# Leftover tiles of a graph-attention kernel: four limits in place of a table, found on VectorE and TensorE

**Trace summary.** The page is one execution under the profiler, slowest core; times in us unless marked ns, Lnnn a source line. Parts: engine busy times, 40 slices in busy tenths (PEclk is TensorE's granted clock), DMA queues, the critical chain, the costliest instruction groups (busy, mean ns, idle before and its releaser), DMA issues.

```text
span 431.0 us, 5055 instructions
## 1 busy us (share of the span) xinstructions
PE 384.4 (89%) x1853; PEld 299.1 (69%) x1853; DVE 351.4 (82%) x416; ACT 261.8 (61%) x264; POOL 80.3 (19%) x164
## 2 busy tenths in 40 slices
PE   5990575199999999999999999999999999999994
PEld 1640353088888888877788888878777777777772
DVE  6940678898878867799988999989799959899745
ACT  2760164456555669788658686578646784678312
POOL 6699990100000000101011010101101010101000
PEclk9996586579999999999999999999999999999999
DMA  7977810510000000964555635453241345471303
GB/s 268 374 195 23 31 8 1 154 42 0 2 0 2 0 2 0 323 190 127 166 148 148 194 107 185 125 168 97 61 136 50 97 123 160 110 236 50 97 2 117
DMA packets 23883, 46.55 MB, mean 108 GB/s; under 512 B 1878, under 2 KB 2218, under 8 KB 23858
## 3 DMA queue, kind: packets, MB, share of 16 engines
q1 hardware_dynamic: 12770, 24.78, 21.9%
q0 software_dynamic: 11088, 21.44, 18.3%
HBM read 43.02 MB, written 2.56 MB: 106 GB/s over the span
## 4 chain that ended last, share of the span: by engine, by line
issue 39%; PE 35%; POOL 15%; DVE 5%; DMA 4%; DVEq 1%; ACT 0%; SPq 0%; POOLq 0%
PE PS L1072 16%; PE PS L1116 15%; POOL wh L482 4%; DMA xt<-in_xT 3%; PE PS L1055 3%; POOL left L402 2%; POOL here L464 2%; POOL tu L451 1%; DMA wh<-in_splT 1%; DVE xl L514 1%; PE PS L1082 1%; POOL wf L428 0%; DVE ex L632 0%; DVE scrap L604 0%; DVE v L704 0%
## 5 line engine op out<-in xcount | busy, mean ns | idle before, releaser
L1116 PE MATMUL PS<-wh,s 128*128 128x512 f32 (+1 forms) x720 | 226.0, 393 | 2.4 <-ACT s L889 1.2
L1116 PEld LDWEIGHTS PS<-wh,s 128*128 128x128 f32 (+1 forms) x720 | 133.4, 185 | 37.5 <-ACT s L889 4.8
L1116 PE MATMUL PS<-wl,s 128*128 128x512 f32 (+1 forms) x360 | 141.1, 392 | 0.0
L889 ACT ACTIVATE s<-v 128x1280 fp32r<-128x1280 f32 (+1 forms) x32 | 40.0, 1251 | 64.9 <-DVE v L704 64.9
L1116 PEld LDWEIGHTS PS<-wl,s 128*128 128x128 f32 (+1 forms) x360 | 66.8, 185 | 15.1
L482 POOL DMA_DIRECT2D wh<-in_splT x32 | 22.9, 716 | 279.4 <-PE PS L1116 170.0
L1020 PE MATMUL PS<-oh,still 128*128 128x320 bf16 (+37 forms) x257 | 32.7, 278 | 24.9 <-DVE still L505 24.9
L698 DVE SCALAR_TENSOR_TENSOR v<-v,v 128x1280 f32<-128x1280 f32 (+1 forms) x32 | 46.5, 1454 | 4.8 <-ACT v L875 4.8
L704 DVE SCALAR_TENSOR_TENSOR v<-v,v 128x1280 f32<-128x1280 f32 (+1 forms) x32 | 46.8, 1461 | 3.7 <-DVE v L700 0.5
L1020 PEld LDWEIGHTS PS<-oh,still 128*128 128x128 bf16 x257 | 22.0, 112 | 39.6 <-DVE oh L491 30.1
L700 DVE SCALAR_TENSOR_TENSOR v<-v,v 128x1280 f32<-128x1280 f32 (+1 forms) x32 | 46.5, 1454 | 0.0
(11 more groups left out here) (144 smaller groups left out, 399.2 us busy)
## 6 DMA issues: line engine op xcount, KB each, us to landing
wh<-in_splT POOLq DMA_DIRECT2D x32, 512.0 KB, 4.6
wring<-in_splT SPq DMA_DIRECT2D x21, 512.0 KB, 5.0
xt<-in_xT SPq DMA_DIRECT2D x1, 2500.0 KB, 11.7
xn<-in_x SPq DMA_DIRECT2D x1, 2304.0 KB
xh<-in_x POOLq DMA_DIRECT2D x1, 2304.0 KB, 12.9
out<-xr SPq DMA_DIRECT2D x9, 256.0 KB
wh<-in_baseT POOLq DMA_DIRECT2D x4, 512.0 KB, 5.1
wring<-in_baseT SPq DMA_DIRECT2D x3, 512.0 KB, 4.2
```

The lines of the kernel that those rows point to most:

```text
L889: e.activation(parts(sh, u), bufs(u)[0], ACT.Relu).then_inc(s_shi, 1)
L1116: m = e.matmul(PS[0:rows(w), w % 8, :], sx[:, ic, tl * 128:tl * 128 + rows(w)], wx[:, ic, :], start=first and n == 0, stop=last and n == 2)
```

**Old kernel.**

- median of 3 runs: 431.59 us (430.97 to 431.74)
- the profiled execution: 432.78 us
- its span: 431.0 us
- PE busy: 384.4 us (89%)
- DVE busy: 351.4 us (82%)
- ACT busy: 261.8 us (61%)
- POOL busy: 80.3 us (19%)
- mean granted clock of TensorE: 0.950
- POOL in the chain that ended last: 15%

**Task.**

```python
HW = h @ W
s = HW @ a[:OUT_F, 0]
t = HW @ a[OUT_F:, 0]
e = leaky_relu(s[row] + t[col], negative_slope=0.2)
m = segment_max(e, row, num_segments=N_NODES)
ex = exp(e - m[row])
den = segment_sum(ex, row, num_segments=N_NODES)
att = ex / den[row]
agg = segment_sum(att[:, None] * h[col], row, num_segments=N_NODES)
basis = _b_splines(agg, grid)              # 8 coefficients for each element
out = silu(agg) @ base_w.T + einsum('nip,oip->no', basis, spline_w)
result = layernorm(x + out)                # row = src, col = dst
```

**Change tried.** The table is replaced by four limits: first and last leftover tile, first and last block of 32 nodes. The loop does all tiles and all blocks between them (one turn, on a tile of padding, where no tile has an edge outside). VectorE finds the flags with two tiles of each of 84 partitions, TensorE transposes 8 rows of 84, VectorE takes the greatest, TensorE transposes 8 values and VectorE takes the greatest of the two halves; the steps are spread over the blocks. GpSimd only fills constants and issues transfers. `REACH` follows a parabola instead of steps of 5 (its sum over the 21 blocks goes from 2900 to 2936), the `left_key` steps go to ScalarE (a square) and VectorE, and `x_low` is done one block at a time at blocks 14 to 19 instead of 16 to 20.

```diff
-WHOLE = 1.5 * 2.0 ** 23
 TB = 8
 NB = NC // TB
 NV = NC - 1
+NOWHERE = 1255
 RB = 4
-MID, PER_TILE, PER_BATCH = 42, 75, 602
-REACH = [5 * (18, 22, 24, 26, 28, 30, 30, 32, 32, 32, 32)[min(b, NB - 1 - b)] for b in range(NB)]
+MID, PER_TILE, PER_BATCH = 45, 75, 602
+WIDE, NARROW = 158.0, 90.0
+STEP, HALFWAY = 75.25, (NC - 1) / 2
+def reach(t):
+    return WIDE - (WIDE - NARROW) * ((t - HALFWAY) / HALFWAY) ** 2
+REACH = [2 * math.ceil(max(reach(t) + 1 for t in range(TB * b, TB * b + TB)) / 2) for b in range(NB)]
...
-        WA_AT, WT_AT, ST_AT, SC_AT = (0, 1, 2, 3), 5, (7, 8, 9, 10), 11
-        ENDS_AT, LEAST_AT, SCAN_AT, SIZES_AT = 3, 10, 13, 17
-        X_LOW_AT = {16: 1, 17: 2, 18: 3, 19: 4, 20: 5}
-        TABLE = 29
+        WA_AT, WT_AT, ST_AT, SC_AT = (0, 1, 2, 3), 5, (7, 8, 9, 10), 13
+        ENDS_AT, MOST_AT, SIZES_AT = 5, 8, NB - 1
+        X_LOW_AT = {14: 0, 15: 1, 16: 2, 17: 3, 18: 4, 19: 5}
+        TABLE = 21
...
-            e.wait_ge(s_bits, 2)
-            e.wait_ge(s_setup, SETUP["reach"])
-            e.tensor_copy(left_place[:, :], ei[:, 1, :]).then_inc(s_left, 1)
-            e.tensor_copy(left_in[:, :], et[:, 0, :]).then_inc(s_left, 1)
...
-            e.wait_ge(s_ends_r, 1)
-            e.tensor_scalar(wf[:, :, 0:NC], ends[:, :, :], 1 / LW, (1 - LW) / (2 * LW), ALU.mult, ALU.add).then_inc(s_tab, 1)
-            for k in range(2):
-                e.wait_ge(s_tab, k + 1)
-                e.tensor_scalar(wf[:, :, 0:NC], wf[:, :, 0:NC], (WHOLE, -WHOLE)[k], None, ALU.add).then_inc(s_tab, 1)
...
-            e.wait_ge(s_least, 1)
-            e.tensor_scalar(tu[:, 2:3], tu[:, 0:1], -1.0, float(NC), ALU.mult, ALU.add).then_inc(s_tab, 1)
...
-            e.wait_ge(s_scan, 1)
-            e.tensor_tensor(here[:, 1, :], wf[:, 0, :], upto_rest[:, 0:NC + 1], ALU.subtract).then_inc(s_tab, 1)
-            e.wait_ge(s_tab, 23)
-            e.tensor_copy(r_rest[:, :, 0], here[:, 1, :]).then_inc(s_tab, 1)
-            for k in range(2):
-                e.tensor_copy(r_rest[:, :, 1 + k], upto_rest[:, k:k + NC + 1]).then_inc(s_tab, 1)
-            e.tensor_copy(r_size[:, 0:1], tu[:, 2:3]).then_inc(s_tab, 1)
-            e.tensor_copy(r_size[:, 1:2], tu[:, 4:5]).then_inc(s_tab, 1)
-            e.tensor_copy(r_size[:, 2:3], upto_rest[:, NC + 1:]).then_inc(s_tab, 1)
...
+            t = tile_of[0:NBLK, :]
+            e.wait_ge(s_setup, SETUP["tile"])
+            e.tensor_scalar(bend[0:NBLK, 0, :], t, -HALFWAY, None, ALU.add).then_inc(s_bound, 1)
+            e.tensor_scalar(bound[0:NBLK, 0, :], t, STEP, MID - 0.875, ALU.mult, ALU.add).then_inc(s_bound, 1)
...
             e.tensor_scalar(et[:, 1, :], ei[:, 0, :], 127, None, ALU.bitwise_and).then_inc(s_bits, 1)
+            e.wait_ge(s_bits, 1)
+            e.scalar_tensor_tensor(out=left_col[:, :], in0=ei[:, 1, :], scalar=float(NT), in1=et[:, 0, :],
+                                   op0=ALU.mult, op1=ALU.add).then_inc(s_col, 1)
             e.wait_ge(s_setup, SETUP["mid"])
-            e.wait_ge(s_bits, 1)
-            e.tensor_tensor(left_hi[:, :], et[:, 0, :], mid[:, :], ALU.subtract).then_inc(s_hc, 1)
-            e.wait_ge(s_hc, 1)
-            e.scalar_tensor_tensor(out=mk[:, :, :], in0=ei[:, 1, :].unsqueeze(2).broadcast_to([128, NCP, 2]),
-                                   scalar=float(NT), in1=left_hi[:, :].unsqueeze(2).broadcast_to([128, NCP, 2]),
-                                   op0=ALU.mult, op1=ALU.add).then_inc(s_mk, 1)
+            e.wait_ge(s_col, 1)
+            e.tensor_tensor(mk[:, :, :], left_col[:, :].unsqueeze(2).broadcast_to([128, NCP, 2]),
+                            mid[:, :].unsqueeze(2).broadcast_to([128, NCP, 2]), ALU.subtract).then_inc(s_mk, 1)
             e.wait_ge(s_mk, 1)
+            def least_and_most():
+                e.wait_ge(s_dn, 16)
+                e.tensor_reduce(mm[0:NBLK, 0, :], dn[0:NBLK, :, :], AX.X, ALU.min).then_inc(s_tab, 1)
+                e.tensor_reduce(mm[0:NBLK, 1, :], dn[0:NBLK, :, :], AX.X, ALU.max).then_inc(s_tab, 1)
+            def left_tiles():
+                e.wait_ge(s_tab, 2)
+                e.wait_ge(s_bound, 7)
+                for v in range(2):
+                    e.scalar_tensor_tensor(out=outside[0:NBLK, v, :], in0=mm[0:NBLK, v, :], scalar=float(NT),
+                                           in1=bound[0:NBLK, v, :], op0=ALU.mult, op1=(ALU.is_lt, ALU.is_gt)[v]
+                                           ).then_inc(s_tab, 1)
+                e.tensor_scalar(block_of[0:NBLK, :, :], mm[0:NBLK, :, :], 5, None, ALU.arith_shift_right
+                                ).then_inc(s_tab, 1)
+            def left_any():
+                e.wait_ge(s_tab, 4)
+                e.tensor_tensor(outside[0:NBLK, 2, :], outside[0:NBLK, 0, :], outside[0:NBLK, 1, :], ALU.max
+                                ).then_inc(s_tab, 1)
+            def left_ends():
+                f = outside[0:NBLK, 2, :]
+                e.wait_ge(s_tab, 6)
+                e.wait_ge(s_setup, SETUP["up"])
+                e.tensor_tensor(ends[0:NBLK, 0:2, :], way[0:NBLK, :, :], f.unsqueeze(1).broadcast_to([NBLK, 2, 2]),
+                                ALU.mult).then_inc(s_tab, 1)
+                e.scalar_tensor_tensor(out=ends[0:NBLK, 2, :], in0=block_of[0:NBLK, 0, :], scalar=float(LND), in1=f,
+                                       op0=ALU.subtract, op1=ALU.mult, reverse0=True).then_inc(s_tab, 1)
+                e.scalar_tensor_tensor(out=ends[0:NBLK, 3, :], in0=block_of[0:NBLK, 1, :], scalar=1.0, in1=f,
+                                       op0=ALU.add, op1=ALU.mult).then_inc(s_tab, 1)
+            def most_of_tiles():
+                e.wait_ge(s_rt, 1)
+                e.tensor_reduce(most[:, :], PS[0:8, 7, 128:128 + NBLK], AX.X, ALU.max).then_inc(s_tab, 1)
+            def most_of_halves():
+                e.wait_ge(s_rt, 2)
+                e.tensor_reduce(limit[:, 0, :], PS[0:1, 7, 256:264].rearrange("p (k j) -> p k j", j=2), AX.X, ALU.max
+                                ).then_inc(s_tab, 1)
+            def left_none():
+                e.wait_ge(s_tab, 11)
+                e.wait_ge(s_setup, SETUP["limits"])
+                e.tensor_tensor(limit[:, 4, :], limit[:, 0, :], limit[:, 1, :], ALU.mult).then_inc(s_tab, 1)
+                e.tensor_scalar(turns[:, 0:1], limit[:, 0, 0:1], 0.0, None, ALU.is_equal).then_inc(s_tab, 1)
+            def left_limits():
+                e.wait_ge(s_tab, 12)
+                e.tensor_tensor(limit[:, 4, :], limit[:, 4, :], limit[:, 2, :], ALU.add).then_inc(s_tab, 1)
+                e.wait_ge(s_tab, 14)
+                e.scalar_tensor_tensor(out=limit[:, 4, :], in0=limit[:, 3, :], scalar=turns[:, 0:1], in1=limit[:, 4, :],
+                                       op0=ALU.mult, op1=ALU.add).then_inc(s_tab, 1)
+            first_tile, first_block, after_block = (limit[:, 4, k:k + 1] for k in (0, 2, 3))
+            def left_numbers():
+                e.wait_ge(s_tab, 15)
+                e.tensor_copy(r_size[:, 0:4], limit[:, 4, :]).then_inc(s_tab, 1)
+                e.tensor_tensor(turns[:, 1:2], after_block, first_block, ALU.subtract).then_inc(s_tab, 1)
+            def left_table():
+                e.wait_ge(s_tab, 17)
+                e.scalar_tensor_tensor(out=r_size[:, 4:5], in0=limit[:, 4, 1:2], scalar=first_tile, in1=turns[:, 1:2],
+                                       op0=ALU.subtract, op1=ALU.mult).then_inc(s_tab, 1)
+                e.wait_ge(s_setup, SETUP["turn"])
+                e.tensor_scalar(r_rest[:, :, 1], turn_of[:, :], first_tile, turns[:, 1:2], ALU.subtract, ALU.mult
+                                ).then_inc(s_tab, 1)
+            def left_turns():
+                e.wait_ge(s_tab, 19)
+                e.tensor_scalar(r_rest[:, :, 2], r_rest[:, :, 1], turns[:, 1:2], None, ALU.add).then_inc(s_tab, 1)
+                e.tensor_scalar(r_rest[:, :, 0], r_rest[:, :, 1], -1.0, first_block, ALU.mult, ALU.add
+                                ).then_inc(s_tab, 1)
+            def left_inside():
+                e.wait_ge(s_sq, 1)
+                e.wait_ge(s_setup, SETUP["reachcol"])
+                e.tensor_tensor(left_in[:, :], left_sq[:, :], reach_col[:, :], ALU.is_lt).then_inc(s_left, 1)
+            def left_keys():
+                e.wait_ge(s_left, 1)
+                e.scalar_tensor_tensor(out=left_key[:, :, :], in0=left_in[:, :].unsqueeze(2).broadcast_to([128, NCP, 2]),
+                                       scalar=30000.0, in1=left_col[:, :].unsqueeze(2).broadcast_to([128, NCP, 2]),
+                                       op0=ALU.mult, op1=ALU.add).then_inc(s_left, 1)
 
 
             for b in range(NB):
                     e.wait_ge(s_lk, 1)
                 one_hot_still(b)
                 if b == 1:
-                    e.wait_ge(s_dn, 16)
-                    e.tensor_reduce(mm[0:NBLK, :, 0], dn[0:NBLK, :, :], AX.X, ALU.min).then_inc(s_ends, 1)
```

(158 more changed lines are left out.)

7 lines of the change are left out of this document (removed).

**Predicted.** VectorE's waits for GpSimd bound the kernel where the change acts. Waits saved 23.2 us, plus 1.0 us for reduce and scan, minus 4.6 us added work: 19.6 us, so 431.6 becomes 412.0 us, between 408.5 and 416.0 us.

**Outcome.** The kernel now needs 4.2% less time.

The changed kernel takes 413.35 us (median of 4, 412.08 to 414.05) against 431.52 us, a ratio of 0.958 (95% interval 0.955 to 0.960): 18.2 us less. The profiled execution has a span of 411.1 us.

What follows compares the result with a forecast made beforehand.

Steps and rivals of the forecast that it cites:

- the same three waits: VectorE's idle times for GpSimd's reduce, scan and sizes, before the first attention weights: 23.2 us of them go.
- what is saved ahead of the attention weights reaches the end: Behind the three waits TensorE is nearly always busy, so time saved in them should reach the kernel's end.
- The term for loading registers: In VectorE's third wait, about 0.9 us of register loading stays, 0.77 us of it in the chain.
- The term for the added work: On VectorE: 3.0 us small operations, 1.3 us longer rows, 0.3 us wider one-hot matrices; 4.6 us back in all.
- the 16 small ones: VectorE's operations on a few elements between blocks: 0.16 us at work, 0.19 us start to start, 3.0 us together.
- the five on longer rows: On VectorE, the inside test, the keys and three rows of the table: by estimate 1.3 us together.
- no transpose of TensorE: TensorE's transposes, spaced three to four blocks from their readers, should not be waited for.
- TensorE's pause ahead of the attention transposes: TensorE's pause before the first attention transposes was to stay; no size given.
- the slow start: TensorE's slow start after its pause at the first attention transposes was to stay; no size given.
- The rival, a box of leftover tiles with many turns: Loop of leftovers: scattered tiles outside a narrower reach add 12 turns of about 2 us, some 436 us; slower 0.05.

**Why the prediction held, and which of its terms did not.**

**The main cause.** VectorE had stood idle for 24.1 us, in three waits for GpSimd, on the way to the first attention weights. With the table of leftovers (GpSimd's steps, VectorE's reduce and scan) left out of the kernel before and constants in its place, it took 417.3 instead of 431.6 us, although a new idle time of 10.1 us opened. With that one removed too, by reading the broadcast of `trow` from HBM (other values, the same size), VectorE was through its blocks and `x_low` at 51.1 us, against 76.1 us in the kernel before; the kernel as a whole took 414.0 us, since another wait for GpSimd opened (below). The prediction took the same three waits (17.96, 3.37 and 2.77 us) for the source of the gain, and that is confirmed. It forecast 412.0 us, the kernel took 413.35 us. Its step that what is saved ahead of the attention weights reaches the end held to within 1 us: the loop of leftovers began 19.1 us sooner, the medians differ by 18.2 us and the two profiled executions by 19.9 us, and the executions of the changed kernel spread over 2.0 us.

**Why GpSimd was so slow.** Part of its chain was not work. In the trace before, a cast, a subtraction of a 1x1 tile and one of 1x169 on GpSimd, and then the last one-hot of VectorE ahead of each of its three waits:

```profile
16.47 10.65 POOL L402 CAST left<-ei 128x176 f32<-128x176 int32 x1
27.07 0.33 POOL L403 CAST left<-et 128x176 f32<-128x176 int32 x1
...
33.35 0.47 POOL L425 TENSOR_SCALAR wf<-ends 1x336 f32<-1x336 f32 x1
...
45.46 5.97 POOL L451 TENSOR_SCALAR tu<-tu 1x1 f32<-1x1 f32 x1 [0.61 <-DVE tu L542]
51.52 0.22 POOL L453 TENSOR_SCALAR tu<-tu 1x1 f32<-1x1 f32 x1
...
55.33 8.34 POOL L464 TENSOR_TENSOR here<-wf,upto_rest 1x169 f32<-1x169 f32 x1 [0.61 <-DVE upto_rest L546]
```

```profile
26.24 0.68 DVE L505 TENSOR_TENSOR still<-im,lk 128x1024 bf16<-128x1024 f16 x1
...
50.71 0.67 DVE L505 TENSOR_TENSOR still<-im,lk 128x1024 bf16<-128x1024 f16 x1
...
62.59 0.67 DVE L505 TENSOR_TENSOR still<-im,lk 128x1024 bf16<-128x1024 f16 x1
```

The 1x1 subtraction takes 5.97 us, the next one 0.22. Each of the three long ones began while VectorE was at its one-hot comparisons or just taking them up again, and ended within 0.5 us of the moment at which VectorE fell idle (26.9, 51.4 and 63.3 us). The two engines took turns: VectorE waited for GpSimd's answer, and GpSimd gave it only while VectorE stood still. Not all of the first wait was for the table, either: of its 17.96 us, 6.3 us (27.07 to 33.35 us) went to the `left_key` steps, which stood ahead of the table in GpSimd's order, and only 11.5 us to the table's steps. The Trainium skill, "SBUF — State Buffer", section "SBUF: two separate sides", says that VectorE and GpSimd share a pair of ports under an exclusive lock, taken among others by a VectorE instruction with two inputs in SBUF against a GpSimd instruction that reads SBUF, and that the loser is blocked fully. The traces agree and go further: in the kernel before with the table left out and the broadcast read from HBM, where VectorE works through a whole run of such instructions with no gap, one cast of GpSimd did not end for 34.00 us. That the ports are the reason is the page's account; what the traces show is that the long instructions end with VectorE's run, wherever that ends. The prediction had not used this, and its sum did not need it, since the change takes all arithmetic off GpSimd. But the wait would have come back without that part of the change: in that same variant the `left_key` steps are still on GpSimd, and the loop of leftovers stood for 7.77 us, 6.3 us of them for these steps.

**The term for loading registers was too small.** The prediction kept 0.9 us of the third wait for the loads of the loop's sizes into registers, with 0.77 us of it in the chain. Measured in the changed kernel: 3.40 us of idle time, because the load lasted 9.86 us instead of 0.77 us. It now falls into the broadcast of `trow` out of one SBUF partition. With the broadcast read from HBM, where it was over 6 us before the load began, the load took 0.78 us, the idle time went, and the kernel took 408.6 us against 412.15 us without that edit. This is the step that missed, by 2.5 us: the duration was taken from where the load had stood, not from where it would stand. In the kernel before, the waits for GpSimd had held the load back until the broadcast was over.

**The term for the added work was too large.** The prediction put 4.3 us on the small operations and the longer rows. In the trace of the changed kernel they hold VectorE for 2.9 us (2.2 us for the limits, 0.7 us for the inside test and the keys). The miss is in the 16 small ones, 1.5 us instead of 3.0; the five on longer rows hold it for 1.5 us instead of 1.3. For operations that do not wait for each other start 0.07 us apart and not 0.19 us, as those do that wait for the one before (61.04 and 61.23 us in the same trace):

```profile
14.81 0.15 DVE L500 TENSOR_TENSOR ends<-way,outside 84x4 f32<-84x4 f32 x1
14.89 0.15 DVE L502 SCALAR_TENSOR_TENSOR ends<-block_of,outside 84x2 f32<-84x2 int32 x1
14.96 0.15 DVE L504 SCALAR_TENSOR_TENSOR ends<-block_of,outside 84x2 f32<-84x2 int32 x1
15.03 1.38 DVE L419 TENSOR_TENSOR oh<-im,mk 128x2368 bf16<-128x2368 f16 x1
```

Of this, too, a part is hidden behind the long register load: with the steps of the limits left out the kernel took 411.4 instead of 412.15 us, 0.8 us less, and its loop began 1.1 us sooner; with the broadcast read from HBM in both, leaving them out saved 1.9 us, and 2.2 us at the loop. The two misses, 2.5 us of cost left out and 1.4 us too much, and a block 0 that began 0.7 us sooner nearly cancel at the loop's start: 19.1 us sooner, against 19.6 forecast. That they cancel is luck; the closeness of the number says less than the three waits do.

**The rest held.** VectorE waited for no transpose of TensorE. TensorE's pause ahead of the attention transposes is 7.38 us, as it was 7.37. Behind it the granted clock is 0.50 (1.2 GHz) in the first 6 us from the transposes on, in both kernels (84.5 to 90.5 us before, 65.5 to 71.5 us after), and 0.86 and 1.00 in the next 2 us: the slow start stays much as it was. TensorE no longer stands still for 15.9 us among the blocks: from 33 to 44 us its granted clock is 1.00, where it was 0.50 from 37 to 55 us; among the blocks it is at 0.50 only from 45 to 47 us. That should give nothing by itself, as VectorE sets the pace there (busy for 10.96 of the 11 us, TensorE for 7.40); no run tests it alone. The columns of these rows are the stretch, its length, busy time and instructions of PE, PEld, DVE, ACT and POOL, granted clock, DMA share and GB/s; the changed kernel:

```profile
33.00:44.00 11.00, 7.40 (x78) 5.30 (x76) 10.96 (x22) 8.11 (x17) 0.00 (x0) 1.00 0.83 26
44.00:54.30 10.30, 6.03 (x48) 4.04 (x48) 7.19 (x12) 5.66 (x10) 0.00 (x0) 0.83 0.84 33
54.30:67.00 12.70, 1.54 (x5) 0.82 (x5) 10.79 (x28) 4.54 (x6) 1.47 (x2) 0.51 0.41 127
67.00:78.00 11.00, 10.72 (x47) 9.07 (x48) 10.59 (x24) 6.05 (x6) 0.00 (x0) 0.80 0.16 49
```

The rival, a box of leftover tiles with many turns, did not come up: the loop has one turn in the trace. What several turns would cost stays unmeasured.

**What to carry to other kernels.**

Where a fast engine waits for a slow one in its program order, count the whole chain of the slow one and look at how long its smallest operation takes: a 1x1 subtraction of 6 us is waiting, not working. When work moves earlier, look at what else runs at its new place; a duration read where it stood (here 0.77 us for a register load) need not hold where it lands (9.9 us). And a side task left on GpSimd may wait until VectorE has its first gap: beside a run of one-hot comparisons without a gap, a cast took 34.00 us whose like took 0.32 us beside an idle VectorE.

**What the runs showed of the hardware.**

A load of one or two values out of SBUF partition 0 into registers takes 0.49 us (TensorE's sequencer, one value) and 0.77 us (VectorE's, two values) when no transfer is near. The Trainium skill, "DMA: Bandwidth & Descriptors", section "Latency and other measured facts", gives a floor of some 600 ns for such a load; the traces have one above it and one below, at 0.49 us, and here the measurement decides.

Beside a broadcast of `strow`'s partitions 1, 33 and 65 (128 copies of 5,000 bytes in all, 27 GB/s), begun at about 33 us and fading out from 52 to 57 us, VectorE's load took 14.36, 11.87 and 9.88 us when started at 36.5, 41.5 and 44.6 us, and TensorE's 7.73, 4.24 and 3.10 us when started at 41.2, 49.2 and 51.3 us. Read from HBM, the broadcast was over by 38 us or a little later, and the loads took 0.77 to 0.78 and 0.49 us at the same places. A load is slower the busier the transfer still is: a load of three values out of partition 0 for the loop took 1.23 and 1.21 us when it started at 53.6 and 54.2 us, at a DMA share of 0.53 in that time, and 0.77 us when it started at 55.2 us, at a share of 0.25.

The Trainium skill, "SBUF — State Buffer", section "Door 1: The DMA port swizzle", puts partitions 0 to 3 and 32 to 35 on one port of the transfer side, so that `r_size` in partition 0 would share it with two of the three rows read. No run had `r_size` in a partition of another port, so whether it is this port, the partition or the transfer at large that holds the load back stays open. Nor did a load fall into the body of a broadcast that reads HBM: one began at 37.1 us in the tail of such a broadcast, at a DMA share of 0.37, and took 0.77 us, but in the tail of the other kind a load was as short, so that this does not decide it. Shown is that the loads are slow while the broadcast out of SBUF is in full course and short without it.
